# Attention normalised after a transposed output product, all of its low-half subtractions on VectorE, and keys and values in two groups of four heads

## The chip, the cores and the metric

The kernel runs on one core of one Trainium2 chip. The metric is device time in microseconds (us) for one execution of the whole program, eight images in sequence. Smaller is better.

## The reference

Four layers run on x of shape (8, 128, 64, 64) in float32. Two of them are touched:

```python
# layer 0: attention over the 4096 positions of an image
theta, phi, g = w_theta @ x, w_phi @ x, w_g @ x          # 64 x 4096 each
attn = softmax(theta^T phi, axis=-1)                     # 4096 x 4096
out  = w_last @ (attn g^T)^T + x                         # 128 x 4096
# layer 1: 3x3 convolution with dilation 3, FFT, channel attention, gate, inverse FFT (+ x)
# layer 2: 3x3 convolution, 2x up-sampling, leaky ReLU, 2x down-sampling
# layer 3: linear attention, 8 heads of 16 channels
k, v = layernorm(k) * kln_w + kln_b, layernorm(v) * vln_w + vln_b    # per head
kv = k^T v / 4096                                        # 16 x 16 per head
o  = q kv;  u = gelu(o1 (o + x));  out = gelu(o2 u + x)
```

## The kernel before

Everything is written by hand: each engine has its own instruction stream, ordered by semaphores. An outer loop runs over the eight images, and in it the stages follow each other: `prep` (theta, phi, g), the attention blocks, `conv1`, the FFT stages, `conv2`, the resampling, `keys_values`, `mlp`.

**Attention.** The 4096 queries are taken in 8 blocks of 512 (`BW`), the 4096 keys in 32 chunks of 128 (`MC`). Precision comes from splitting each factor into a high and a low half in the fast 32-bit matmul type, so a chunk costs TensorE (PE) five matmuls of 512 columns: two for the scores (L338, L339) and three for the output (L375 to L377). Beside them runs a pass for the *next* block's row maxima (`maxpass`, L326): 32 matmuls into two alternating PSUM banks, each followed by a VectorE (DVE) maximum (L932); they are laid into chunks 1 to 25 of a block, most chunks get one, every fourth or so gets two (`max_steps`). At chunk 27 (`ROW_STEP`) DVE gathers the maxima (`maxima`, L937 to L942) and PE turns them into a row (`rows`, L333).

In chunk i PE issues the scores of chunk i+3, then the maximum pass, then the output product of chunk i. For every chunk ScalarE (ACT) takes the exponential out of PSUM (L726), then copies it to the high half PH (L735), and then the low half PL = P - PH is formed: for even chunks on DVE (L969), for odd ones on GpSimd (POOL, L1252). P, PH and PL have four buffers each. DVE runs the subtraction of chunk i first and then the maxima of the chunk before (`MAX_LAG`).

The end of a block is worked off inside the next one. After chunk 1's exponential ACT copies the output with its sum row to Y (`save`, L718), waiting for the last output product; at chunk 2 (`Z_STEP`) PE runs two float32 matmuls of 512 columns (`finish`: L345 spreads the softmax sum over all partitions, L346 applies `wlast`); DVE takes four reciprocals of 128 columns (`quarter`, L954) at chunks 5 to 11 and one 512-wide product (`update`, L959) at 13; POOL adds it to X (`add`, L1245) at 17. The blocks are written as block 0, a hardware loop of three rounds over two blocks, and block 7; because the loop's column offset is a register, DVE copies the next block's theta to a fixed tile TA (L965), which the maximum pass uses as weights. Block 7 has no maximum pass; seven pieces of the padded image for layer 1 (`padded1`) are made in it instead. The last block's end is worked off in `conv1`.

**Keys and values.** For each of 16 groups of 256 positions, PE makes keys and values (L618), ACT squares (L872), DVE reduces, and normalises them in two instructions (L1159); `product` then does, for each 128 positions, one 128x129 float32 product (L626) and one 128x128 product with ones for column sums (L627). Each float32 matmul is two instructions in the trace. In the first groups `down_rows` (L607) of the resampling is interleaved. At the end DVE combines products, norm weights and biases in seven instructions (L1168 to L1178) and PE goes on to `wq` (L641).

Of the kernel before, what the change touches and what calls it, by code (L numbers as in the profile page):

```python
# [5 lines left out]
B, C, H, W = 8, 128, 64, 64  # L15
# [6 lines left out]
Z_STEP = 2  # L22
# [24 lines left out]
ORDER = [0, 4, 1, 5, 2, 6, 3, 7]  # L47
NGR = C // 2
# [13 lines left out]
def build(nc, T, out):  # L62
# [3 lines left out]
    with ctx:  # L66
# [14 lines left out]
        wlast, sumsel = sb("wlast", [CB, C]), sb("sumsel", [CB + 1, 128])  # L81
# [17 lines left out]
        wq, o1t, o2t = sb("wq", [C, C]), sb("o1t", [C, C]), sb("o2t", [C, C])  # L99
        lncol, lnrow, headm = sb("lncol", [C, 3]), sb("lnrow", [128, 2, C]), sb("headm", [C, C])  # L100
        KVm, MI, GTm, kvt = sb("KVm", [C, C]), sb("MI", [C, C]), sb("GTm", [C, C]), sb("kvt", [C, 2, C])
        kvn = sb("kvn", [128, 2, 2, 2 * C + 1])
        onesq = sb("onesq", [128, 128])
# [15 lines left out]
        TA, at = place("TA", at, [128, 2, BW], f32r)  # L119
# [6 lines left out]
        rec, at = place("rec", at, [128, BW])  # L126
        upd, at = place("upd", at, [128, BW])
# [75 lines left out]
        ta_ready, a_ready, a_used, mx_ready, row_ready, row_written = [sem(n) for n in ("ta_ready", "a_ready", "a_used", "mx_ready", "row_ready", "row_written")]  # L203
        s_ready, exp_done, ph_done, pl_even, pl_odd, pv_done, y_saved, z_ready, upd_ready, x1_done = [sem(n) for n in ("s_ready", "exp_done", "ph_done", "pl_even", "pl_odd", "pv_done", "y_saved", "z_ready", "upd_ready", "x1_done")]
# [20 lines left out]
        started = [t_done, pv_done, pl_even, pl_odd, z_ready, x1_done, a_ready, upd_ready, s1_done, y_done, z_done, s3_ready, s1_ready, o_done, *out_sem]  # L225
# [3 lines left out]
        def plain(engine):  # L229
            engine.nop(nofuse=True)  # L230

        weights = [(ident, "ident"), (wth2, "wth2"), (wph2, "wph2"), (wg, "wg"), (wlast, "wlast"), (sumsel, "sumsel"),
# [3 lines left out]
                   (o2t, "o2t"), (lncol, "lncol"), (lnrow, "lnrow"), (headm, "headm")]  # L236
# [31 lines left out]
        def blocks(engine, b, one):  # L268
            one(b, 0, 0)
            plain(engine)  # L270
            with engine.Fori(0, NB // 2 - 1) as j2:
                one(b, j2 * 2 + 1, 1)
                one(b, j2 * 2 + 2, 0)
            one(b, NB - 1, 1)

        def is_first(j):
            return isinstance(j, int) and j == 0

        def is_last(j):
            return isinstance(j, int) and j == NB - 1  # L280

        def columns(j):
            return slice(j * BW, (j + 1) * BW) if isinstance(j, int) else bass.ds(j * BW, BW)
# [3 lines left out]
        def _(pe):  # L287

            def prep(b):
                for k in range(NB):  # L290
# [5 lines left out]
                    if k == 1:  # L296
                        pe.wait_ge(ta_ready, b * NB + 1)
# [24 lines left out]
            def maxpass(g, par, s):  # L322
# [19 lines left out]
            def finish(g):  # L342
                pe.wait_ge(y_saved, g + 1)
                pe.wait_ge(upd_ready, g + START)
                pe.matmul(psQ[:, :], sumsel[:, :], Y[0:CB + 1, :], start=True, stop=True)  # L345
                pe.matmul(psZ[:, :], wlast[:, :], Y[0:CB, :], start=True, stop=True).then_inc(z_ready, 1)  # L346

            def one(b, j, par):  # L350
                g = b * NB + j
                for i in range(MC):
# [9 lines left out]
                    if i == Z_STEP and not is_first(j):  # L362
                        finish(g - 1)
                    if not is_last(j):
                        if i == 1:
                            pe.wait_ge(ta_ready, g + 2)
                            pe.wait_ge(a_used, (g + 1) * MC)
                        for s in max_steps(i):
                            maxpass(g + 1, 1 - par, s)
# [1035 lines left out]
```

## Time and profile before

| | us |
|---|---|
| median of 3 runs (6821.63 to 6826.19) | 6824.84 |
| the profiled execution, its own time | 6832.21 |
| span of that execution, first to last instruction | 6830.4 |
| one image, start to start | about 849 |
| of it: attention, about | 404 |
| a regular attention block (1 to 6) | 51.6 |

How to read the rows: PE is matmul, PEld its weight loads. A matmul's own duration includes its way through the array, so back-to-back ones overlap; what counts is the distance from one start to the next. A number in square brackets is idle time before an instruction, with what ended it. "PEclk" is the granted TensorE clock, 1.00 being 2.4 GHz and 0.50 being 1.2 GHz. The mean granted clock of this execution is 0.956. A row of a window gives its two ends and its length, then the busy time (and the count) of PE, PEld, DVE, ACT and POOL, then PEclk, the DMA engines' share and GB/s.

### The profile page before, as it was taken

The page shows a single profiled execution, that of the slowest core. Times are in us where ns is not written, and L with a number is a line of the kernel's source. Part 1 is how long each engine was busy: PE and PEld are TensorE (multiplying, and loading weights), DVE is VectorE, ACT ScalarE, POOL GpSimd, SP SyncE. Part 2 cuts the span into 40 slices and gives each one's busy share as a digit, 9 for nine tenths or more (in the row PEclk, how much of TensorE's full clock was granted, in tenths as well). Part 3 has the DMA queues.
Part 4 walks back from the last instruction along what each step waited for, and adds up shares of the span by engine and source line. Part 5 has one row for each costly group of instructions (what it writes and reads, how often), then busy time and mean ns, then how long its engine had stood idle before and what let it go on. Part 6 is the DMA issues. An engine that isn't in the chain of part 4 may idle for free.

```text
span 6830.4 us, 124417 instructions
## 1 busy us (share of the span) xinstructions
PE 6428.4 (94%) x37544; PEld 4768.3 (70%) x37544; DVE 4105.4 (60%) x7684; ACT 3938.8 (58%) x7171; POOL 2157.8 (32%) x2444
## 2 busy tenths in 40 slices
PE   7999999999999999999999999999999999999999
PEld 4667956679566885668856688566885668856688
DVE  6763667536675366754577545775457754577545
ACT  5774357643676436764367643676436764367643
POOL 3450234402344023440234402344023441234411
PEclk9999899999999999999899998999989999899998
DMA  0000000000000000000000000000000000000000
GB/s 26 0 0 1 0 26 0 0 1 0 26 0 0 1 0 26 0 0 1 2 24 0 0 1 7 19 0 0 1 8 18 0 1 1 15 11 0 1 1 13
DMA packets 22905, 40.45 MB, mean 6 GB/s; under 512 B 4100, under 2 KB 5900, under 8 KB 22540
## 3 DMA queue, kind: packets, MB, share of 16 engines
q1 hardware_dynamic: 22539, 35.78, 1.6%
q8 instruction: 206, 3.38, 0.2%
q14 instruction: 160, 1.30, 0.1%
HBM read 18.99 MB, written 16.78 MB: 5 GB/s over the span
## 4 chain that ended last, share of the span: by engine, by line
PE 40%; issue 31%; POOL 20%; DVE 5%; ACT 3%; DMA 1%; POOLq 1%; SPq 0%; DVEq 0%; ACTq 0%
POOL PL L1252 19%; PE bank L499 6%; PE bank L607 4%; PE bank L579 4%; PE bank L392 4%; PE bank L618 2%; PE bank L559 2%; PE bank L569 1%; DVE mx L932 1%; PE bank L412 1%; PE bank L467 1%; PE bank L404 1%; POOL X_sb L1245 1%; PE bank L560 1%; PE bank L561 1%
## 5 line engine op out<-in xcount | busy, mean ns | idle before, releaser
L1252 POOL TENSOR_TENSOR PL<-P,PH 128x512 fp32r<-128x512 f32 x1024 | 1396.0, 1363 | 1805.9 <-ACT PH L735 1805.9
L932 DVE TENSOR_REDUCE mx<-bank 128x1 f32<-128x512 f32 x2048 | 1343.0, 683 | 354.8 <-PE bank L326 332.0
L726 ACT ACTIVATE P<-bank 128x512 f32<-128x512 f32 x2048 | 1217.0, 594 | 517.6 <-PE bank L339 490.2
L735 ACT ACTIVATE PH<-P 128x512 fp32r<-128x512 f32 x2048 | 1293.3, 632 | 61.2
L969 DVE TENSOR_TENSOR PL<-P,PH 128x512 fp32r<-128x512 f32 x1024 | 914.4, 893 | 561.3 <-ACT PH L735 554.0
L326 PE MATMUL bank<-PhS,TA 128*128 128x512 f32 x2048 | 786.0, 416 | 107.2 <-DVE mx L932 76.7
L338 PE MATMUL bank<-ThH,PhS 128*128 (+1 forms) x2048 | 824.6, 403 | 39.7 <-ACT P L726 33.6
L375 PE MATMUL bank<-PH,gH 128*65 128x512 f32 x2048 | 823.8, 402 | 21.8 <-POOL PL L1252 17.4
L339 PE MATMUL bank<-ThL,PhA 66*128 (+1 forms) x2048 | 819.3, 400 | 0.0
L377 PE MATMUL bank<-PL,gH 128*65 128x512 f32 x2048 | 811.0, 396 | 0.0
L376 PE MATMUL bank<-PH,gL 128*65 128x512 f32 x2048 | 810.0, 396 | 0.0
L326 PEld LDWEIGHTS bank<-PhS,TA 128*128 128x128 f32 x2048 | 385.8, 190 | 358.7 <-DVE mx L932 243.5
L338 PEld LDWEIGHTS bank<-ThH,PhS 128*128 128x128 f32 x2048 | 390.5, 191 | 272.7 <-ACT P L726 72.6
L339 PEld LDWEIGHTS bank<-ThL,PhA 66*128 66x128 f32 x2048 | 391.1, 191 | 88.2
L375 PEld LDWEIGHTS bank<-PH,gH 128*65 128x65 f32 x2048 | 280.6, 137 | 230.7 <-DVE PL L969 86.1
L377 PEld LDWEIGHTS bank<-PL,gH 128*65 128x65 f32 x2048 | 278.5, 136 | 196.9 <-issue 2.8
L376 PEld LDWEIGHTS bank<-PH,gL 128*65 128x65 f32 x2048 | 280.2, 137 | 162.5 <-issue 2.8
L1324 POOL CAST XgH<-XhH 66x132 fp32r x512 | 208.7, 408 | 549.8 <-PE bank L561 433.0
L836 ACT ACTIVATE S1H<-bank 66x276 fp32r<-66x276 f32 x512 | 203.6, 398 | 275.8 <-PE bank L561 275.8
L579 PE MATMUL bank<-dnw_sb,Yt 128*69 128x64 f32 x4096 | 346.6, 228 | 4.5 <-DVE Yt L1108 4.5
L579 PEld LDWEIGHTS bank<-dnw_sb,Yt 128*69 128x69 f32 x4096 | 310.9, 142 | 16.5 <-DVE Yt L1108 5.8
L607 PE MATMUL bank<-dnm_sb,Z 69*128 69x64 f32 x2048 | 305.9, 324 | 4.1 <-DVE Z L1113 4.1
(238 smaller groups left out, 11325.0 us busy)
## 6 DMA issues: line engine op xcount, KB each, us to landing
X_sb<-x SPq DMA_DIRECT2D x64, 256.0 KB, 3.8
out<-oo SPq DMA_DIRECT2D x64, 256.0 KB, 2.9
w<-w SPq DMA_DIRECT2D x1, 576.0 KB
w<-w SPq DMA_DIRECT2D x1, 288.0 KB
wkv<-wkv SPq DMA_DIRECT2D x1, 128.0 KB
lnrow_sb<-lnrow SPq DMA_DIRECT2D x1, 128.0 KB
ident_sb<-ident SPq DMA_DIRECT2D x1, 64.0 KB
wth_sb<-wth SPq DMA_DIRECT2D x1, 64.0 KB
```

The source lines that it names most:

```text
L326: pe.matmul(psA[s % 2][:, :], TA[:, par, t * 128:(t + 1) * 128], PhS[:, k * BW:(k + 1) * BW], start=True, stop=True).then_inc(a_ready, 1)
L338: pe.matmul(psS[i % 2][:, :], PhS[:, i * 128:(i + 1) * 128], ThH[:, blk], start=True, stop=False)
L339: pe.matmul(psS[i % 2][:, :], PhA[:, i * 128:(i + 1) * 128], ThL[:, blk], start=False, stop=True).then_inc(s_ready, 1)
L375: pe.matmul(psY[par][0:CB + 1, :], gH[:, i, :], PH[:, i % 4, :], start=i == 0, stop=False)
L376: pe.matmul(psY[par][0:CB + 1, :], gL[:, i, :], PH[:, i % 4, :], start=False, stop=False)
L377: pe.matmul(psY[par][0:CB + 1, :], gH[:, i, :], PL[:, i % 4, :], start=False, stop=i == MC - 1).then_inc(pv_done, 1)
L579: last = pe.matmul(bank[6 + s][0:HK, (c * 2 + h) * W:(c * 2 + h + 1) * W], Yt[:, s, c * HU + h * HK:c * HU + (h + 1) * HK], dnw[:, :], sta ...
L726: act.activation(P[:, i % 4, :], psS[i % 2][:, :], ACT.Exp).then_inc(exp_done, 1)
L735: act.activation(PH[:, i % 4, :], P[:, i % 4, :], ACT.Copy).then_inc(ph_done, 1)
L932: v.reduce_max(mx8[:, t, k:k + 1], psA[s % 2][:, :], AX.X).then_inc(a_used, 1)
L969: v.tensor_tensor(PL[:, i % 4, :], P[:, i % 4, :], PH[:, i % 4, :].bitcast(f32), ALU.subtract).then_inc(pl_even, 1)
L1252: pool.tensor_tensor(PL[:, i % 4, :], P[:, i % 4, :], PH[:, i % 4, :].bitcast(f32), ALU.subtract).then_inc(pl_odd, 1)
```

## The change

- The eight blocks are written out, without the hardware loop; TA and its copies go, the maximum pass reads theta itself.
- All 32 low-half subtractions of a block are on DVE, none on POOL.
- `save` is after chunk 3's exponential. `finish` becomes `outputs` at chunk 5: four products of 129 columns, with Y as the weights, so that positions are on partitions and the softmax sum is one column of them. DVE takes reciprocals of four columns and scales (`scaled`, chunk 7); PE transposes back (`back`, chunk 9); DVE adds to X straight from PSUM (`add`, chunk 11).
- In layer 3 the heads are in two groups of four, each with a ones column: one 65x65 product per group and 128 positions in place of the 128x129 and the 128x128; DVE normalises 256 positions in one instruction; norm weights and biases are applied by two pairs of small matmuls with copies between.

```diff
-Z_STEP = 2
+SAVE_STEP, Z_STEP, SCALE_STEP, BACK_STEP, ADD_STEP = 3, 5, 7, 9, 11
         def blocks(engine, b, one):
-            one(b, 0, 0)
-            plain(engine)
-            with engine.Fori(0, NB // 2 - 1) as j2:
-                one(b, j2 * 2 + 1, 1)
-                one(b, j2 * 2 + 2, 0)
-            one(b, NB - 1, 1)
+            for j in range(NB):
+                one(b, j, j % 2)
+                plain(engine)
             # tensor
-                pe.matmul(psA[s % 2][:, :], TA[:, par, t * 128:(t + 1) * 128], PhS[:, k * BW:(k + 1) * BW],
+                pe.matmul(psA[s % 2][:, :], ThH[:, j * BW + t * 128:j * BW + (t + 1) * 128], PhS[:, k * BW:(k + 1) * BW],
-            def finish(g):
+            def outputs(g):
                 pe.wait_ge(y_saved, g + 1)
-                pe.wait_ge(upd_ready, g + START)
-                pe.matmul(psQ[:, :], sumsel[:, :], Y[0:CB + 1, :], start=True, stop=True)
-                pe.matmul(psZ[:, :], wlast[:, :], Y[0:CB, :], start=True, stop=True).then_inc(z_ready, 1)
+                pe.wait_ge(x1_done, g + START)
+                for t in range(4):
+                    last = pe.matmul((psZ, psQ)[t // 2][:, (t % 2) * ZW:(t % 2) * ZW + C + 1], Y[0:CB + 1, t * 128:(t + 1) * 128], wlast[:, :],
+                                     start=True, stop=True)
+                last.then_inc(z_ready, 1)
+            def back(g):
+                pe.wait_ge(zs_done, g + 1 + START)
+                for t in range(4):
+                    last = pe.transpose(psZ[:, t * 128:(t + 1) * 128], Zs[:, t, :], ident[:, :])
+                last.then_inc(zt_ready, 1)
@@ conv1
-                    if r == 2:
-                        finish(b * NB + (NB - 1))
+                    if r == 1:
+                        outputs(b * NB + (NB - 1))
+                    if r == 2:
+                        back(b * NB + (NB - 1))
@@ keys_values, product
-                        pe.matmul(bank[4][:, 0:C + 1], kvn[:, q % 2, s, 0:C], kvn[:, q % 2, s, C:2 * C + 1], start=first, stop=final)
-                        last = pe.matmul(bank[5][:, 0:C], onesq[:, :], kvn[:, q % 2, s, C:2 * C], start=first, stop=final)
+                        for h in range(2):
+                            last = pe.matmul(bank[4 + h][0:CH + 1, 0:CH + 1], kvn[:, q % 2, 4 * s + 2 * h, :], kvn[:, q % 2, 4 * s + 2 * h + 1, :],
+                                             start=q == 0 and s == 0, stop=q == NG3 - 1 and s == 1)
@@ keys_values, end: a pair of products with lnk, then one with lnv, then two accumulating ones with wq
             # scalar
-                    if i == 1 and not is_first(j):
+                    if i == SAVE_STEP and not is_first(j):
                         save(g - 1, 1 - par)
             # vector
+            def scaled(g):
+                v.wait_ge(z_ready, g + 1)
+                for h in range(2):
+                    last = v.reciprocal(rec[:, 2 * h:2 * h + 2], (psZ, psQ)[h][:, C:C + ZW + 1:ZW])
+                last.then_inc(rec_ready, 1)
+                v.wait_ge(rec_ready, g + 1)
+                for h in range(2):
+                    last = v.tensor_tensor(Zs[:, 2 * h:2 * h + 2, :], (psZ, psQ)[h][:, 0:2 * ZW].rearrange(...)[:, :, 0:C],
+                                           rep(rec[:, 2 * h:2 * h + 2], 2, C), ALU.mult)
+                last.then_inc(zs_done, 1)
+            def add(j, g):
+                v.wait_ge(zt_ready, g + 1)
+                v.tensor_tensor(X[:, columns(j)], psZ[:, :], X[:, columns(j)], ALU.add).then_inc(x1_done, 1)
-                    if i == 0 and not is_last(j):
-                        v.tensor_copy(TA[:, 1 - par, :], ThH[:, columns(j + 1)]).then_inc(ta_ready, 1)
-                    if i % 2 == 0:
-                        v.wait_ge(ph_done, g * MC + (i + 1))
-                        v.tensor_tensor(PL[:, i % 4, :], P[:, i % 4, :], PH[:, i % 4, :].bitcast(f32), ALU.subtract).then_inc(pl_even, 1)
+                    v.wait_ge(ph_done, g * MC + (i + 1))
+                    v.tensor_tensor(PL[:, i % 4, :], P[:, i % 4, :], PH[:, i % 4, :].bitcast(f32), ALU.subtract).then_inc(pl_done, 1)
-                    if not is_first(j) and i % 2 == 1 and 5 <= i < 13:
-                        quarter(g - 1, (i - 5) // 2)
-                    if i == 13 and not is_first(j):
-                        update(g - 1)
+                    if i == SCALE_STEP and not is_first(j):
+                        scaled(g - 1)
+                    if i == ADD_STEP and not is_first(j):
+                        add(j - 1, g - 1)
             # gpsimd
-                for i in range(1, MC, 2):
-                    pool.wait_ge(ph_done, g * MC + (i + 1))
-                    pool.tensor_tensor(PL[:, i % 4, :], P[:, i % 4, :], PH[:, i % 4, :].bitcast(f32), ALU.subtract).then_inc(pl_odd, 1)
-                    if i == 17 and not is_first(j):
-                        add(j - 1, g - 1)
```

## Rows read from the trace of the kernel before

**Rows 1.** The page: span and part 1, busy time of each engine.
```profile
span 6830.4 us, 124417 instructions
PE 6428.4 (94%) x37544; PEld 4768.3 (70%) x37544; DVE 4105.4 (60%) x7684; ACT 3938.8 (58%) x7171; POOL 2157.8 (32%) x2444
```

**Rows 2.** Windows of the second image: regular block, block 7, conv1, two in layer 3.
```profile
1080.90:1132.60 51.70, 49.53 (x206) 31.76 (x205) 38.71 (x58) 39.86 (x67) 22.98 (x17) 1.00 0.00 0
1287.40:1329.00 41.60, 38.77 (x158) 23.48 (x157) 20.94 (x27) 37.41 (x69) 23.05 (x17) 1.00 0.00 1
1329.00:1366.20 37.20, 36.81 (x149) 27.35 (x147) 9.46 (x13) 10.91 (x16) 20.89 (x8) 1.00 0.00 1
...
1629.70:1650.20 20.50, 20.50 (x91) 19.78 (x89) 1.38 (x2) 1.79 (x3) 0.00 (x0) 0.50 0.00 0
...
1646.50:1705.30 58.80, 55.87 (x353) 51.65 (x353) 29.30 (x83) 14.63 (x36) 0.00 (x0) 0.88 0.00 1
```

**Rows 3.** Timeline of PE in that block: start, duration, line, count [idle before].
```profile
1081.16 0.40 PE L376 MATMUL bank<-PH,gL 128*65 128x512 f32 x1
1081.39 0.40 PE L377 MATMUL bank<-PL,gH 128*65 128x512 f32 x1
1082.39 0.50 PE L338 MATMUL bank<-ThH,PhS 128*128 x1 [0.60 <-ACT P L726]
...
1084.55 1.02 PE L345 MATMUL bank<-Y,sumsel_sb 65*128 65x512 f32 x2
...
1086.56 0.50 PE L326 MATMUL bank<-PhS,TA 128*128 128x512 f32 x1
...
1095.49 0.39 PE L326 MATMUL bank<-PhS,TA 128*128 128x512 f32 x1
1096.52 0.50 PE L326 MATMUL bank<-PhS,TA 128*128 128x512 f32 x1 [0.64 <-DVE mx L932]
...
1102.19 0.40 PE L339 MATMUL bank<-ThL,PhA 66*128 x1
1103.45 0.50 PE L326 MATMUL bank<-PhS,TA 128*128 128x512 f32 x1 [0.86 <-DVE mx L932]
...
1125.74 1.03 PE L333 MATMUL bank<-ident_sb,mxHL 128*2 128x128 f32 x8
```

**Rows 4.** Timeline of ACT at the start of that block.
```profile
1080.74 0.59 ACT L718 ACTIVATE Y<-bank 65x512 f32<-65x512 f32 x1 [1.21 <-PE bank L377]
```

**Rows 5.** Lines of DVE in that block: busy us, mean ns | idle before.
```profile
L932 DVE TENSOR_REDUCE mx<-bank 128x1 f32<-128x512 f32 x32 | 21.1, 683 | 5.9 <-PE bank L326 5.5
L969 DVE TENSOR_TENSOR PL<-P,PH 128x512 fp32r<-128x512 f32 x16 | 14.4, 902 | 6.9 <-ACT PH L735 6.8
```

**Rows 6.** Timeline of DVE later in that block.
```profile
1113.80 1.74 DVE L969 TENSOR_TENSOR PL<-P,PH 128x512 fp32r<-128x512 f32 x1
...
1116.66 0.68 DVE L969 TENSOR_TENSOR PL<-P,PH 128x512 fp32r<-128x512 f32 x1
1117.26 0.68 DVE L932 TENSOR_REDUCE mx<-bank 128x1 f32<-128x512 f32 x1
```

**Rows 7.** Timeline of POOL at the same place.
```profile
1113.70 1.29 POOL L1252 TENSOR_TENSOR PL<-P,PH 128x512 fp32r<-128x512 f32 x1 [1.45 <-ACT PH L735]
```

**Rows 8.** Instructions of line 1053 in layer 1: min/median/max ns.
```profile
L1053 DVE TENSOR_TENSOR PL<-X_sb,PH x64: 692/694/697, 590.3 to 6550.0; 128x512 fp32r<-128x512 f32 x64
```

**Rows 9.** Timeline in keys and values, first image.
```profile
815.64 0.39 PE L626 MATMUL bank<-kvn_sb 128*128 128x129 f32 x2
...
815.86 0.39 PE L627 MATMUL bank<-kvn_sb,onesq_sb 128*128 128x128 f32 x2
...
817.96 0.49 PE L626 MATMUL bank<-kvn_sb 128*128 128x129 f32 x2 [0.27 <-DVE kvn_sb L1159]
```

**Rows 10.** Timeline in the FFT stage, second image: small float32 matmuls.
```profile
1368.69 7.48 PE L404 MATMUL bank<-eyecg_sb,Fc 128*64 128x68 f32 x117 [2.34 <-ACT Fc L742]
```

**Rows 11.** Timeline at the end of keys and values, first image.
```profile
858.46 0.79 PE L641 MATMUL bank<-wq_sb,KVm_sb 128*128 128x128 f32 x2 [2.13 <-DVE KVm_sb L1178]
```

More of the change, by code:

```diff
@@ L47 @@
 ORDER = [0, 4, 1, 5, 2, 6, 3, 7]
+CH, HG = C // 2, 4
 NGR = C // 2
@@ L639, in keys_values @@
                         product(q - 3)
+                pe.wait_ge(kv_step, 4 * b + 1)
+                for h in range(2):
+                    last = pe.matmul(bank[6][0:CH + 1, h * CH:(h + 1) * CH], kvt[:, h, :], lnk[:, h, :], start=True, stop=True)
+                last.then_inc(kv_step, 1)
+                pe.wait_ge(kv_step, 4 * b + 3)
+                for h in range(2):
+                    last = pe.matmul(bank[7][0:CH, h * CH:(h + 1) * CH], kvt[:, 2 + h, 0:CH], lnv[:, h, :], start=True, stop=True)
+                last.then_inc(kv_step, 1)
                 pe.wait_ge(kvm_done, b + 1)
-                pe.matmul(bank[0][:, 0:C], KVm[:, :], wq[:, :], start=True, stop=True).then_inc(m_ready, 1)
+                for h in range(2):
+                    last = pe.matmul(bank[0][:, 0:C], KVm[:, h, :], wq[:, h, :], start=h == 0, stop=h == 1)
+                last.then_inc(m_ready, 1)
                 pe.wait_ge(mi_done, b + 1)
@@ L988, in layer1 @@
                     if r == 0:
-                        for q in range(4):
-                            quarter(b * NB + (NB - 1), q)
-                        update(b * NB + (NB - 1))
+                        scaled(b * NB + (NB - 1))
+                    if r == 1:
+                        add(NB - 1, b * NB + (NB - 1))
                     if r == 2:
@@ L1288, in _ @@
                 zeros((PH1, PL1), DIL, zero1)
-                blocks(pool, b, one)
-                pool.wait_ge(x1_done, (b + 1) * NB + START)
                 pool.wait_ge(c1_ready, b * NB + 1)
@@ L1335, in host @@
     z["wg"] = np.asarray(inp["L0_conv_w_g"]).T
-    z["wlast"] = np.asarray(inp["L0_conv_w_last"]).T
-    s = np.zeros((CB + 1, 128), np.float32)
-    s[CB] = 1
-    z["sumsel"] = s
+    t = np.concatenate([np.asarray(inp["L0_conv_w_last"]).T, np.zeros((CB, 1), np.float32)], 1)
+    s = np.zeros((1, C + 1), np.float32)
+    s[0, C] = 1
+    z["wlast"] = np.concatenate([t, s], 0)
     z["ident"] = np.eye(128, dtype=np.float32)
@@ L1383, in host @@
     qkv = g("L3_conv_qkv_w").reshape(HEADS, 3, HD, C)
-    z["wq"] = qkv[:, 0].reshape(C, C)
-    z["wkv"] = np.concatenate([qkv[:, 1].reshape(C, C), qkv[:, 2].reshape(C, C)], 0).T
+    z["wq"] = qkv[:, 0].reshape(2, CH, C).transpose(1, 0, 2)
+    z["wkv"] = np.concatenate([qkv[4 * h:4 * h + 4, t].reshape(CH, C) for h in range(2) for t in (1, 2)], 0).T
     z["o1t"], z["o2t"] = g("L3_conv_o1_w").T, g("L3_conv_o2_w").T
-    z["lncol"] = np.stack([g("L3_conv_kln_w").reshape(C), g("L3_conv_kln_b").reshape(C), np.zeros(C, np.float32)], 1)
-    z["lnrow"] = np.broadcast_to(np.stack([g("L3_conv_vln_w").reshape(C), g("L3_conv_vln_b").reshape(C)]), (128, 2, C))
-    z["headm"] = np.kron(np.eye(HEADS), np.ones((HD, HD))) / N
+    for name, part in (("lnk", "k"), ("lnv", "v")):
+        w, bias = [g(f"L3_conv_{part}ln_{n}").reshape(2, CH) for n in "wb"]
+        z[name] = np.stack([np.concatenate([np.diag(w[h]), bias[h][None]], 0) for h in range(2)], 1)
+    z["headm"] = np.stack([np.kron(np.eye(HG), np.ones((HD, HD))) / N] * 2, 1)
     return {k: np.ascontiguousarray(v, dtype=np.float32) for k, v in z.items()}
```

101 lines of the change are left out of this document (39 added, 62 removed).

## The prediction, made before the changed kernel was run

> **What bounds the kernel now.** I read the page first: PE is busy 94% of the span, the others 60% or less [rows 1]. That is an average, so the windows come next. Attention is about 404 of an image's 849 us, and six of its eight blocks are the same 51.6 us [rows 2]. In such a block PE is busy 49.5 us, but busy includes the way through the array, so I go by starts: back-to-back 512-column matmuls start 0.233 us apart (1081.16 to 1081.39 [rows 3]; 0.233 is the median gap of the block). A block has 160 for scores and outputs and 32 for maxima: 192 x 0.233 = 44.7. The finish takes 1084.55 to 1086.56 = 2.0, the row of maxima about 0.9 (1.03 with its pipe) [rows 3]. That makes 47.6 of necessary PE time, and 4.0 us in which PE issues nothing.
>
> The timeline shows where they are. PE stops 0.77 (1081.39 to 1082.39, less a pace) for an exponential that is late because ACT stood 1.21 in the save, waiting for the previous block's last product [rows 3, 4]. It stops 0.80 and 1.03 for maxima [rows 3]: DVE is behind there. The remaining 1.4 are short waits, which I don't show singly. So PE bounds a block and DVE disturbs it; ACT, busy 39.9 of 51.7, does not [rows 2].
>
> DVE's delay has one visible source. Its subtraction takes 902 ns on average [rows 5], yet single ones take 0.68 and 1.74; the long one (1113.80) starts 0.1 us after a POOL subtraction (1113.70, 1.29 long) and ends after it [rows 6, 7]. The same shape on DVE in layer 1, where POOL does nothing, takes 692 to 697 ns in all 64 cases [rows 8].
>
> **The change, part by part.**
>
> *Subtractions.* DVE gets 16 more per block. The trace has none of these with POOL silent in attention, so bounds: 0.68 to 0.69 [rows 6, 8] and 0.90 [rows 5]. I take 0.69, since no GpSimd work is left in the blocks. With overlap the next instruction starts 0.60 later (1116.66 to 1117.26) [rows 6]; a maximum likewise costs 0.60 after a maximum (0.68 less the same 0.08). The Trainium skill, page "SBUF — State Buffer", section "SBUF: two separate sides", says that a DVE operation with two SBUF inputs and a GpSimd operation reading SBUF take an exclusive lock, and the loser waits out the whole instruction; by that rule all 32 cost the short duration, and by the mean of the row they cost the long one, which is rival 1.
>
> DVE's load then, where maxima are due (chunks 1 to 25): 25 x 0.60 + 32 x 0.60 = 34.2, plus scaling and the add. The add is as wide as a subtraction, 0.6. Scaling has no row: two 256-wide products and two reciprocals of two columns are no less than one 512-wide step (0.6) and no more than two and a bit (1.4); I take 1.1, since four short instructions have four starts. Together 35.9. PE there: (125 + 32) x 0.233 = 36.6 plus 1.3 (next paragraph) = 37.9. DVE fits, 2 us below PE. In the other chunks PE needs 5 x 0.233 = 1.17 each and DVE 0.6.
>
> *Block end.* Removed: 2.0 of float32 matmuls, four long reciprocals, the theta copy. Added: four products of 129 columns, two instructions each, at 0.11 a piece (L626, two in 0.22) [rows 9] = 0.9, and four transposes at the same 0.11 = 0.4: 1.3. The save moves behind chunk 3, where the last product is long done: its 0.77 goes. The stops of 0.80 and 1.03 go with the reciprocals and the POOL collisions.
>
> *New waits.* Scaling stands in DVE's queue at chunk 7, in front of chunk 8's subtraction and chunk 7's maximum. Stepping: DVE ends chunk 6's maximum 1.45 after PE starts chunk 6 (three matmuls 0.7, some 0.15 to hand over, 0.6), scaling to 2.55, subtraction to 3.15, maximum to 3.75; PE wants that maximum for the second pass of chunk 8 (a double one) at 3.5. I put 0.45 with the latency. At chunk 27 the gathering of maxima now stands behind a subtraction that POOL had before, 0.6 of DVE in front of the row; PE has other work for part of it: 0.3 (0 to 0.6). Of the small waits I leave half, 0.7.
>
> New block: 44.7 + 1.3 + 0.9 + 0.45 + 0.3 + 0.7 = 48.3, that is -3.3; with no waits left 46.9 (-4.7), with the old 4.0 of waits 50.9 (-0.7). Six blocks: -19.8 (-28 to -4).
>
> *Block 0* has no block end; only small waits go: -0.4 (-1.4 to 0). *Block 7* has no maxima: PE needs 160 x 0.233 + 1.3 = 38.6 of today's 41.6 [rows 2]; its last subtraction is on DVE (0.69) and not on POOL (1.29). ACT, busy 37.4 there, is close, so -2.4 (-3.0 to -1). *conv1* is PE-bound (36.8 of 37.2) [rows 2]: 2.0 becomes 1.3, -0.7; the chain of the last 512 columns to the padded image has until the seventh of conv1's eight steps, so its order costs nothing; were that cover gone, about 1 us per image.
>
> *Loop written out, TA removed:* no time of its own. The block shown begins with the loop's jump, and its one stop there is the save's [rows 3, 4]. The first maximum pass of an image waits for phi anyway, so the theta copy on POOL was not last there.
>
> *Layer 3.* Per 256 positions eight product instructions at 0.11 [rows 9] become eight with 64-column weights and 65 columns. The nearest row, 64-column weights with 68 columns, gives 7.48/117 = 0.064 [rows 10]. So 0.88 becomes 0.51, 16 x 0.37 = 5.9 per image at most. But every second product already waits for DVE (0.27 idle at 817.96) [rows 9], and a shorter one before it only lengthens that: half counts, 3.0. One normalising instruction for two saves 0.08 on that chain, together 0.6. At the end PE stood 2.13 for DVE's seven steps [rows 11]; now copy, matmul pair, copy, matmul pair, mask. A matmul hop is about 0.8 [rows 11], a DVE step 2.13/7 = 0.3: five DVE steps and two hops are 3.1, so +0.9. Sum -2.7 (-5.9 to +2).
>
> Per image: -19.8 - 0.4 - 2.4 - 0.7 - 2.7 = -26.0. Eight images: -208. The profiled execution would be 6832.2 - 208 = 6624; the median of runs lies 7.4 below that execution, so **6617 us**. Its own range, by the bounds: the low ends sum to -39 per image (-310), of which I take nine tenths, 6540; above, halfway from -26 to the sum of the high ends (-4), -15 per image, 6705.
>
> **The rivals.**
>
> 1. *DVE becomes the bound.* The subtraction stays at 0.90, pace 0.82: chunks 1 to 25 need 25 x 0.82 + 32 x 0.60 + 1.7 = 41.4, the other seven 8.2 + 0.9, block 50.5, -1.1. Six blocks -6.6, block 0 nothing, the rest -5.8: -12.4 x 8 = -99, **6726**. For it: 902 is the mean of this very line. Against it: rows 8, and that the long ones come beside POOL. A variant ends slower: at about 0.98 a block is 52.4 and all is eaten up.
>
> 2. *The waits only move.* In-order queues hand them round, a block keeps 4.0 of stops: -0.7 x 6, with block 7 at -1, conv1 at -0.7 and layer 3 at +2, is -3.9 per image, -31, **6794**. For it: DVE would be at 95% of PE where maxima are due.
>
> 3. *The clock falls in keys and values, and the result is slower.* That stage runs at a mean granted clock of 0.88, and a stretch of 20.5 us at its start runs at 0.50 although PE is busy all of it, with small matmuls (L607) [rows 2]. The change makes the products there small too. If the whole stage were granted 0.50: PE's 55.9 less 5.9, times 0.88/0.50, is 88, plus 2.9 idle, 91 instead of 58.8: +32 per image against -23.3 elsewhere, +70 in all, **6895**. It decides from +23 per image, a mean clock of about 0.55. Against it: L404's equally small products follow each other 0.064 apart, the pace of the full clock [rows 10], and the stage's mean is nearer to 1 than to 0.5.
>
> The Trainium skill, "TensorE: Matmul & The Clock Gate", section "What's actually happening", says that the halved clock is the default and that recent activity of PE releases it; by that rule the smaller products here speak against the change. It fits the trace only in part, since PE was busy all through the 0.50 stretch.
>
> **How the numbers follow.** Forecast 0.76, rival 1 0.12 (and 0.02 for its slow variant), rival 2 0.06, rival 3 0.04. The range takes in the forecast's own and rival 1: 6540 to 6740. This kernel's measurement tells about 0.2% (14 us) from no change; 6794 is 0.45% faster, but as an end of its case it may as well come out the same. Faster: 0.76 + 0.12 + half of 0.06 = 0.91; same 0.04 with a little of the others; slower 0.05.
>
> **What would show it.** Right: block starts about 48.3 apart, DVE's subtraction near 0.69 with no tail to 1.7, no PE stop at the block start, short stops at chunk 8 and before the row at chunk 27; the float32 products of the block end 1.3 together; layer 3's products near 0.064 apart. Wrong: subtractions at 0.8 or more with POOL silent; PE stopping at each double pass; a longer low-clock stretch in keys and values; a gap between blocks, from code that is no longer a loop.

## The result, and the profile after

| | before | after |
|---|---|---|
| median of runs, us | 6825.17 (6821.63 to 6826.19) | **6586.85** (6582.99 to 6594.78) |
| the profiled execution, its own time / span | 6832.21 / 6830.4 | 6585.78 / 6583.9 |
| mean granted clock of that execution | 0.956 | 0.952 |

The ratio is 0.9653 (95% interval 0.9636 to 0.967): 3.5% faster, 238 us. The prediction was 6617, with 6540 to 6740 as its range.

Where they come from, by stage, in the two profiled executions, which lie 246 us apart and not 238. The first two columns are the mean distance between the first PE starts of two stages, the difference is summed over eight images; "expected" is the prediction's term times eight.

| stage | before, us per image | after | difference, 8 images | expected |
|---|---|---|---|---|
| block 0 | 48.30 | 47.35 | -7.6 | -3.2 |
| blocks 1 to 6 | 309.68 | 285.79 | -191.2 | -158 |
| block 7 | 41.58 | 38.16 | -27.4 | -19.2 |
| conv1 | 39.72 | 38.28 | -11.6 | -5.6 |
| layer 3 (first L602 to the end of the image) | 102.50 | 100.69 | -14.5 | -21.6 |
| all the rest | 308.2 | 308.9 | +6.4 | 0 |

The code of "all the rest" is the same before and after, but for the theta copy in `prep`. Summed over the images these stages differ by up to 14 us among the runs below that leave them alone, so the 6.4 tell nothing.

The page of after: busy time by engine, and the chain that ended last.

```profile
PE 6281.3 (95%) x38136; PEld 4808.4 (73%) x38136; DVE 4316.1 (66%) x8507; ACT 3928.1 (60%) x7171; POOL 673.6 (10%) x1348
...
PE 83%; DVE 8%; issue 4%; ACT 4%; DMA 1%; SPq 0%; DVEq 0%; ACTq 0%; POOL 0%; POOLq 0%
```

POOL went from 2157.8 us [rows 1] to 673.6, DVE from 60% to 66%, and PE holds 83% of the chain. One regular block, block 7 and conv1 of the second image, as in [rows 2] (ends and length, then busy PE, PEld, DVE, ACT, POOL, then PEclk, DMA share, GB/s):

```profile
993.08:1040.66 47.58, 47.37 (x214) 32.82 (x212) 42.12 (x73) 39.66 (x67) 0.00 (x0) 1.00 0.00 1
1231.25:1269.40 38.15, 37.59 (x165) 24.40 (x164) 25.68 (x42) 35.98 (x67) 0.00 (x0) 1.00 0.01 2
1269.40:1305.60 36.20, 35.96 (x157) 28.17 (x155) 6.97 (x13) 11.12 (x17) 19.73 (x8) 1.00 0.00 0
```

The block took 51.70 and takes 47.58; PE has nothing under way for 0.2 us of it, where it was 2.2. The timeline of PE in this block shows each term of the prediction's sum:

```profile
993.54 0.40 PE L370 MATMUL bank<-PL,gH 128*65 128x512 f32 x1
993.78 0.40 PE L324 MATMUL bank<-ThH,PhS 128*128 128x512 f32 x1
...
1000.03 1.06 PE L332 MATMUL bank<-wlast_sb,Y 65*128 65x129 f32 x8
1000.84 0.48 PE L312 MATMUL bank<-PhS,ThH 128*128 128x512 f32 x1
...
1005.11 1.01 PE L312 MATMUL bank<-PhS,ThH 128*128 128x512 f32 x2
1005.96 0.39 PE L368 MATMUL bank<-PH,gH 128*65 128x512 f32 x1
...
1007.12 0.60 PE L339 MATMUL bank<-ident_sb,Zs 128*128 128x128 f32 x4
1007.47 0.48 PE L312 MATMUL bank<-PhS,ThH 128*128 128x512 f32 x1
...
1033.35 0.40 PE L325 MATMUL bank<-ThL,PhA 66*128 66x512 f32 x1
1033.84 1.03 PE L319 MATMUL bank<-ident_sb,mxHL 128*2 128x128 f32 x8
1034.80 0.45 PE L368 MATMUL bank<-PH,gH 128*65 128x512 f32 x1
```

Read by starts: at the block start the next score follows 0.24 after the last output product, where [rows 3] had 1.00. The eight output instructions take 0.81, the four transposes 0.35. At chunk 8 two maximum products take 0.85 where two paces are 0.47: a stop of 0.38. Before the row of maxima 0.49 pass instead of a pace: a stop of 0.26. The row takes 0.96. DVE in the same block, around the scaling:

```profile
1002.75 0.69 DVE L937 TENSOR_REDUCE mx<-bank 128x1 f32<-128x512 f32 x1
1003.35 0.23 DVE L960 RECIPROCAL rec<-bank 128x2 f32<-128x2 f32 x2
1003.61 0.76 DVE L964 TENSOR_TENSOR Zs<-bank,rec 128x256 f32<-128x256 f32 x2
1004.29 0.68 DVE L976 TENSOR_TENSOR PL<-P,PH 128x512 fp32r<-128x512 f32 x1
1004.89 0.68 DVE L937 TENSOR_REDUCE mx<-bank 128x1 f32<-128x512 f32 x1
```

and the line of the subtraction on the page, all 2048 of the execution (busy us, mean ns):

```profile
L976 DVE TENSOR_TENSOR PL<-P,PH 128x512 fp32r<-128x512 f32 x2048 | 1395.9, 684 | 320.6 <-ACT PH L740 318.6
```

The longest of the 2048 takes 0.695: there is no tail like the 1.74 of [rows 6]. The scaling, 1003.35 to 1004.29, is 0.94.

### The profile page after: what moved, and what is told of

Same layout as the page of the kernel before. It is cut to its first block, busy times and chain, and to the rows that moved or that the text cites. A ratio compares the mean times of both kernels' runs of the same rounds, so it can differ in the third digit from the quotient of the medians.

```text
span 6583.9 us, 120957 instructions
## 1 busy us (share of the span) xinstructions
PE 6281.3 (95%) x38136; PEld 4808.4 (73%) x38136; DVE 4316.1 (66%) x8507; ACT 3928.1 (60%) x7171; POOL 673.6 (10%) x1348
## 4 chain that ended last, share of the span: by engine, by line
PE 83%; DVE 8%; issue 4%; ACT 4%; DMA 1%; SPq 0%; DVEq 0%; ACTq 0%; POOL 0%; POOLq 0%
PE bank L312 7%; PE bank L324 7%; PE bank L325 7%; PE bank L368 7%; PE bank L494 7%; PE bank L370 7%; PE bank L369 7%; PE bank L602 5%; PE bank L387 4%; PE bank L574 4%; DVE mx L937 3%; PE bank L613 2%; PE bank L554 2%; PE bank L564 1%; PE bank L399 1%
## 5 line engine op out<-in xcount | busy, mean ns | idle before, releaser
L976 DVE TENSOR_TENSOR PL<-P,PH 128x512 fp32r<-128x512 f32 x2048 | 1395.9, 684 | 320.6 <-ACT PH L740 318.6
L937 DVE TENSOR_REDUCE mx<-bank 128x1 f32<-128x512 f32 x2048 | 1362.3, 686 | 141.8 <-PE bank L312 86.9
L312 PE MATMUL bank<-PhS,ThH 128*128 128x512 f32 x2048 | 787.1, 417 | 41.6 <-DVE PhS L926 28.2
L324 PE MATMUL bank<-ThH,PhS 128*128 128x512 f32 x2048 | 820.2, 401 | 6.6 <-ACT ThL L712 6.2
L325 PE MATMUL bank<-ThL,PhA 66*128 66x512 f32 x2048 | 819.6, 400 | 0.0
L312 PEld LDWEIGHTS bank<-PhS,ThH 128*128 128x128 f32 x2048 | 386.4, 191 | 244.4 <-DVE mx L937 167.9
L1273 POOL MEMSET Fc<- 64x4096 f32 x8 | 28.1, 3515 | 3092.7 <-PE bank L387 3092.7
L602 PE MATMUL bank<-dnm_sb,Z 69*128 69x64 f32 x2048 | 326.2, 337 | 4.1 <-DVE Z L1120 4.1
L602 PEld LDWEIGHTS bank<-dnm_sb,Z 69*128 69x128 f32 x2048 | 321.9, 252 | 5.9 <-DVE Z L1120 5.2
```

Of the source, the lines that this page charges most:

```text
L312: pe.matmul(psA[s % 2][:, :], ThH[:, j * BW + t * 128:j * BW + (t + 1) * 128], PhS[:, k * BW:(k + 1) * BW], start=True, stop=True).then_in ...
L324: pe.matmul(psS[i % 2][:, :], PhS[:, i * 128:(i + 1) * 128], ThH[:, blk], start=True, stop=False)
L325: pe.matmul(psS[i % 2][:, :], PhA[:, i * 128:(i + 1) * 128], ThL[:, blk], start=False, stop=True).then_inc(s_ready, 1)
L602: last = pe.matmul(bank[p % 2][:, s * H:(s + 1) * H], Z[:, h, 8 * ORDER[p] + s, :], dnm[:, h, :], start=h == 0, stop=h == 1)
L937: v.reduce_max(mx8[:, t, k:k + 1], psA[s % 2][:, :], AX.X).then_inc(a_used, 1)
L976: v.tensor_tensor(PL[:, i % 4, :], P[:, i % 4, :], PH[:, i % 4, :].bitcast(f32), ALU.subtract).then_inc(pl_done, 1)
```

## The experiments

Each was timed beside the kernel before on the same chip; ratios are to that one. A block is the distance between the first output products of two regular blocks of the second image. The edits are shown shortened: "..." and words in brackets stand for code that is left out, and a line that begins with # tells what the code does.

**1. The new block end alone.** Before, with save, outputs, scaling, transposes and add as in the change. Odd subtractions stay on POOL; the loop, TA and layer 3 stay.

```diff
+SAVE_STEP, Z_STEP, SCALE_STEP, BACK_STEP, ADD_STEP = 3, 5, 7, 9, 11
-    finish(g - 1) ... quarter(g - 1, k) ... update(g - 1) ... POOL: add(j - 1, g - 1)
+    outputs(g - 1) ... scaled(g - 1) ... back(g - 1) ... DVE: add(j - 1, g - 1)
```

> The kernel before with the new end of a block alone (save at chunk 3, four transposed products, scaling on four columns, transpose back, add on VectorE); the odd subtractions stay on GpSimd, the loop and layer 3 stay. Theory (the stops came from VectorE's reciprocals and the save, and GpSimd's subtractions only made single subtractions long): 0.77 of the save, 0.8 of float32 products and about 1.4 of the 1.83 us of stops at maxima go; a block takes 48.5 to 49.0, about 6700. Rival (the collisions with GpSimd alone delay VectorE): only 0.77 and 0.8 go, block 50.0, about 6760.

Measured: 6711.38, ratio 0.9824 (0.9808 to 0.984), a block of 49.71. That lies between the two expectations. Of the 1.9 that the block gained, 1.6 are the save (0.77) and the shorter products (0.84); the stops at maxima are hardly better. Subtractions of DVE and of POOL at the same time (start, duration):

```profile
1021.19 1.40 DVE L986 TENSOR_TENSOR PL<-P,PH 128x512 fp32r<-128x512 f32 x1
...
1028.22 1.75 DVE L986 TENSOR_TENSOR PL<-P,PH 128x512 fp32r<-128x512 f32 x1
...
1020.75 1.30 POOL L1265 TENSOR_TENSOR PL<-P,PH 128x512 fp32r<-128x512 f32 x1 [2.63 <-ACT PH L746]
...
1028.12 1.30 POOL L1265 TENSOR_TENSOR PL<-P,PH 128x512 fp32r<-128x512 f32 x1 [3.29 <-ACT PH L746]
```

and the two places in that block where PE stands for the maximum right behind each of them:

```profile
1023.25 0.50 PE L327 MATMUL bank<-PhS,TA 128*128 128x512 f32 x1 [0.85 <-DVE mx L943]
...
1030.62 0.50 PE L327 MATMUL bank<-PhS,TA 128*128 128x512 f32 x1 [0.87 <-DVE mx L943]
```

So stops like those of [rows 3] are still there, without any long reciprocal. A short step of the new block end stands ahead of each long subtraction, the scaling (0.94) and the add (0.68); but the kernel after has the same two steps without POOL's subtractions, and its longest such stop is 0.38. The collisions make the difference.

**2. All subtractions on DVE alone.** Before, with the old block end and its four reciprocals.

```diff
-                    if i % 2 == 0:
+                    # every chunk
-    POOL: for i in range(1, MC, 2): PL of the odd chunks
```

> The kernel before with all subtractions on VectorE, nothing else changed; GpSimd keeps the one add per block. Theory: VectorE has 34.2 + four reciprocals at 0.87 + update 0.6 + theta copy 0.4 = 38.7 where TensorE has 38.6, so it is the bound in chunks 5 to 13, the save's 0.77 stays: block 50.5 to 51.5, 6760 to 6825. Rival (collisions alone are the cause): the two stops of 1.83 and the small waits go, block 48.8, about 6700.

Measured: 6828.39, ratio 0.9996 (0.9987 to 1.0006): no change, just above the range of the theory. The subtraction is short at once, yet the block takes 51.93. The lines of DVE in it (busy us, mean ns), and one of the places among the reciprocals where PE stands for a maximum:

```profile
L968 DVE TENSOR_TENSOR PL<-P,PH 128x512 fp32r<-128x512 f32 x32 | 22.0, 691 | 4.7 <-ACT PH L735 4.6
L932 DVE TENSOR_REDUCE mx<-bank 128x1 f32<-128x512 f32 x32 | 21.3, 682 | 2.5 <-PE bank L326 2.0
L954 DVE RECIPROCAL rec<-bank 128x128 f32<-128x128 f32 x4 | 3.8, 946 | 0.0
```

```profile
1039.82 0.50 PE L326 MATMUL bank<-PhS,TA 128*128 128x512 f32 x1 [0.78 <-DVE mx L932]
```

Four reciprocals of 0.946 come in eight chunks, as much time as five and a half subtractions. In that stretch (1034.4 to 1045.6) DVE has no idle time: it is the bound, as expected of this kernel, although no subtraction in it is slow. The zero is a balance. Per image the six regular blocks became 1.9 us longer in all, while block 0, which has no reciprocals, became 1.2 shorter and block 7, which has no maxima, 1.05.

**3. Both together**, still with the hardware loop, TA and the old layer 3.

> The kernel before with two parts of the change together: the new block end and all subtractions on VectorE. The hardware loop, TA and the old layer 3 stay. One part alone gave 6711 (-117), the other alone 6828 (0). Theory (the parts need each other: the moved subtractions fit on VectorE only once the four reciprocals are gone, and the block end is rid of all its stops only once the collisions are): about 6600, that is some 110 us more than the sum of the two; regular blocks 47.6 to 47.9. Rival (each part is worth what it gave alone, and the rest came with the written-out blocks): about 6711, blocks 49.7.

Measured: 6586.46, ratio 0.964 (0.9626 to 0.9653), a block of 47.59. One part alone gave 117 us, the other none, the two together 245. They need each other, and with them the whole gain is there, within the interval.

**4. The loop written out alone.**

```diff
-            with engine.Fori(0, NB // 2 - 1) as j2: ...
+            for j in range(NB): one(b, j, j % 2); plain(engine)
```

> The kernel before with the eight blocks written out in place of the hardware loop, nothing else changed. Theory: no time of its own, 6825 within 5 us, block starts 51.6 apart. Rivals: jumps had a hidden cost, 3 per image of about 0.5 us, so 10 to 15 us faster; or straight code costs 0.25 us at one place per image as one block in the changed kernel shows (47.85 for 47.6), 2 us slower.

Measured: 6825.52, ratio 0.9993 (0.9984 to 1.0003). Nothing, although the instruction queues fetched more (6.35 MB against 4.68 on the pages).

**5. After with the old layer 3.** `product`, the normalisation and the end of `keys_values` are those of before.

> The changed kernel with layer 3's keys and values as before (128x129 and 128x128 products, two normalising instructions, the seven-step end). By the prediction's term of 2.7 us per image: 6587 + 21.6 = 6609. By the stages of the two traces (keys and values 13.6, mlp 4.6 shorter): 6605. Rival, that the smaller products lower TensorE's clock and give back what they save: 6587 to 6592.

Measured: 6597.11, ratio 0.9654 (0.9637 to 0.967). By the ratio on its own chip that is the time of after (0.9653); by the medians 10 us more. The 21.6 expected of layer 3 are not there. The traces say how much is: in the six kernels traced with the old layer 3 it takes 811 to 828 us of the execution (mean 821), in the six with the new one and no filler 806 to 816 (mean 812), so it gained some 10. Experiments 10 and 11 go on from this.

**6. A POOL subtraction put beside DVE's.** After, with a POOL instruction for each odd chunk that works on constants; nothing reads its result.

```diff
+                for i in range(1, MC, 2):
+                    pool.wait_ge(ph_done, g * MC + (i + 1))
+                    pool.tensor_tensor(spare, w3H (512 columns), w3L (512 columns), ALU.subtract)
```

> The kernel after, with a GpSimd subtraction of two 128x512 constants added for each odd chunk of attention, right behind that chunk's PH; its result goes to a spare tile that nothing reads, so the computed outputs are the same. All 32 subtractions of a block stay on VectorE, as in the kernel after. Theory (VectorE's long subtractions come from a GpSimd instruction that reads SBUF beside them): VectorE's subtraction goes from a mean of 684 ns to 0.85-1.05 us with single ones of 1.3-1.8, VectorE's work in chunks 1 to 25 rises from about 36 to over 40 us against 38 for TensorE, regular blocks 50-53 us instead of 47.6, total 6700-6850. Rival (the price of the old share was the work that GpSimd did late, not what it did to VectorE): the subtractions stay at 0.68-0.72, total 6580-6600.

Measured: 6836.22, ratio 1.0012 (1.0003 to 1.0022). The whole gain is gone, and the block takes 51.59. DVE's line in it, and one collision in the timelines of DVE and POOL with what it does to PE:

```profile
L978 DVE TENSOR_TENSOR PL<-P,PH 128x512 fp32r<-128x512 f32 x32 | 29.4, 922 | 1.7 <-ACT PH L742 1.6
```

```profile
1034.06 1.78 DVE L978 TENSOR_TENSOR PL<-P,PH 128x512 fp32r<-128x512 f32 x1
...
1034.00 1.29 POOL L1252 TENSOR_TENSOR spare_sb<-w3H_sb,w3L_sb 128x512 f32<-128x512 f32 x1 [1.01 <-ACT PH L742]
...
1036.51 0.49 PE L314 MATMUL bank<-PhS,ThH 128*128 128x512 f32 x1 [1.11 <-DVE mx L939]
```

The POOL instruction shares no data with DVE's, and neither waits for the other; only their time is shared. The one that starts 0.06 later ends 0.55 after the other has ended, nearly its own length; PE stands 1.11 for the maximum behind it.

**7. A POOL memset in the same place**, of about the same length, which reads no SBUF.

```diff
+                    pool.memset(spare (1408 columns), 0.0)
```

> The kernel after, with a GpSimd memset of a spare 128x1408 tile added for each odd chunk at the same place: GpSimd is about as busy as with the subtraction of constants, but reads no SBUF. The tile is read by nothing, so the outputs are the same. Theory (it is the reading of SBUF that holds VectorE's two-input operation up): subtractions stay at 0.68-0.72, total 6580-6600. Rival (any GpSimd access to SBUF holds VectorE up): subtractions 0.85-1.05 us, blocks 50-53 us, total 6700-6850, as in the run with the subtraction.

Measured: 6589.2, ratio 0.9651 (0.9635 to 0.9667), a block of 47.56: the time of after.

```profile
1001.76 0.68 DVE L978 TENSOR_TENSOR PL<-P,PH 128x512 fp32r<-128x512 f32 x1
...
1001.08 1.27 POOL L1252 MEMSET spare_sb<- 128x1408 f32 x1 [1.03 <-ACT PH L742]
```

POOL is nearly as busy (20.67 us of the block, against 23.96 in experiment 6), and DVE doesn't notice: the longest of its 2048 subtractions is 0.695. The two runs differ by 247 us. So neither the time that POOL is busy nor its writing holds DVE up; what is left is its reading of SBUF, or its being arithmetic, which no run here tells apart. The Trainium skill, "SBUF — State Buffer", section "SBUF: two separate sides", says that a DVE operation with two SBUF inputs and a GpSimd operation that reads SBUF exclude each other; these two runs agree with it.

**8. The save back at chunk 1.**

```diff
-SAVE_STEP ... = 3
+SAVE_STEP ... = 1
```

> The kernel after, with the save of the output put back behind chunk 1's exponential (SAVE_STEP 1 instead of 3). Theory: ScalarE again waits for the last output product of the block before, TensorE stops about 0.77 us at each of the 7 block starts of an image, 56 x 0.77 = 43 us, total about 6630. Rival (the stop only takes over time that is lost a few chunks later anyway, at chunk 8): under 15 us, 6587-6602.

Measured: 6636.08, ratio 0.9722 (0.9705 to 0.9738), 49 us more than after. The old stop is back:

```profile
994.65 0.59 ACT L723 ACTIVATE Y<-bank 65x512 f32<-65x512 f32 x1 [1.27 <-PE bank L370]
...
995.38 0.40 PE L370 MATMUL bank<-PL,gH 128*65 128x512 f32 x1
996.29 0.50 PE L324 MATMUL bank<-ThH,PhS 128*128 128x512 f32 x1 [0.52 <-ACT P L731]
```

0.91 from start to start, 0.68 over a pace (the 0.23 from one matmul to the next). The first matmul after a stop is followed 0.34 later, 0.1 more than a pace; with such restarts the block is 0.82 longer (48.40). Block 7, which has no maximum pass, is 1.34 longer.

**9. The scaling in two halves**, at chunks 6 and 9, and the maximum pass ending a chunk earlier.

```diff
-SCALE_STEP, BACK_STEP, ADD_STEP = 7, 9, 11
+SCALE_STEP, BACK_STEP, ADD_STEP = (6, 9), 11, 13
-            lo, hi = 1, ROW_STEP - MAX_LAG
+            lo, hi = 1, ROW_STEP - MAX_LAG - 1
```

> The kernel after, with the scaling in two halves (two columns of reciprocals and one product of 256 each) at chunks 6 and 9, the transposes at 11, the add at 13, and the maximum pass ending one chunk earlier. Theory: the stop of 0.28-0.4 us at chunk 8 and that of 0.26 before the row at chunk 27 go, up to 0.65 us for each of 48 blocks, -15 to -31 us, total 6555-6572. Rival (VectorE has so little to spare in chunks 1 to 25 that a denser maximum pass, or each half, stops TensorE elsewhere): within 10 us of 6587, or longer.

Measured: 6587.33, ratio 0.9645 (0.9629 to 0.9661): the rival's time. A block is 0.09 shorter (0.14 in the mean of all 48). The stop before the row falls from 0.26 to 0.10, but the denser maximum pass stops PE at other chunks (0.36 between two maximum products, and 0.46 instead of 0.23 ahead of one).

**10. Wide products among the small ones of `down_rows`.** After, with three products of constants per call (512, 384 and 256 columns) into columns that the call then overwrites.

```diff
+                    if s in (0, 2, 4):
+                        pe.matmul(bank[p % 2][:, s * H:8 * H], w3H ..., w3H ..., start=True, stop=True)
```

> The kernel after, with three wide products of constants (512, 384 and 256 columns, fast 32-bit type) put among the sixteen small ones of each call of down_rows (L602); they write columns of the same bank that the small ones overwrite, so the outputs are the same. In the kernel after, the 96 small instructions at the start of this stage take 0.20 us each, 19.4 us at a granted clock of 0.50 with TensorE busy throughout; the filler is 8 x 1152 columns per image, 4.2 us at 0.233 per 512 columns, 8.4 at the half clock. Theory (it is the kind of work, many short products behind as many weight loads, during which the full clock is not granted, and wide products bring it back): the start of the stage goes from 19 to about 13 us per image, later low-clock stretches shrink too, 5 to 10 us per image less, total 6505-6550. Rival (the clock falls here for another reason): the filler costs its 4 to 8 us per image, total 6610-6650.

Measured: 6620.28, ratio 0.9696 (0.9679 to 0.9714), 33 us more. From the first small product to the first keys and values 21.8 us pass instead of 19.2, at the same granted clock (in after, then here; PEclk is the number behind POOL's):

```profile
1568.60:1587.80 19.20, 19.18 (x97) 19.18 (x97) 2.18 (x2) 0.60 (x1) 0.00 (x0) 0.54 0.00 1
```

```profile
1566.50:1588.30 21.80, 21.78 (x106) 21.55 (x106) 2.18 (x2) 0.60 (x1) 0.00 (x0) 0.54 0.00 1
```

The theory fell for this stretch: the wide products cost their own time and the clock stayed. What holds it at the lower level there is open. Five of the eight calls come later, among the keys and values, and there this run's granted clock is higher than in after, 0.88 against 0.83:

```profile
1588.30:1646.30 58.00, 53.05 (x368) 47.31 (x368) 28.00 (x67) 14.63 (x36) 0.00 (x0) 0.88 0.00 1
```

**11. One wide product ahead of each group of keys and values.**

```diff
+                    pe.matmul(psT[q % 4][:, :], w3H ..., w3H ..., start=True, stop=True)
                     for s in range(2): ... keys and values of the group
```

> The kernel after, with one wide product of constants (512 columns, fast 32-bit type) ahead of each group of keys and values (16 per image, in the bank that the group overwrites; outputs the same). Filler 16 x 0.233 = 3.7 us per image at the full clock, 7.5 at half. In the kernel after, the stage has 34 to 38 us at the half clock per image, in the one before 27 to 33. Theory (the smaller products of layer 3 cost some of the clock, and wide ones give it back): under 30 us at the half clock in the stage, total 6560-6590. Rival (the products of keys and values have nothing to do with the clock): half-clock time unchanged, total 6590-6640, less where TensorE has idle time to take the filler.

Measured: 6589.26, ratio 0.9657 (0.9638 to 0.9676). Here the clock does answer. The stage from the first keys and values to the last product, second image, of after, of experiment 3 (old layer 3) and of this run:

```profile
1587.80:1645.00 57.20, 52.82 (x353) 46.78 (x352) 28.28 (x69) 14.63 (x36) 0.00 (x0) 0.83 0.00 1
```

```profile
1584.30:1641.70 57.40, 54.80 (x353) 50.50 (x352) 29.37 (x83) 14.62 (x36) 0.00 (x0) 0.91 0.00 1
```

```profile
1584.50:1639.80 55.30, 50.36 (x368) 46.17 (x366) 28.37 (x68) 14.33 (x36) 0.00 (x0) 0.91 0.00 1
```

PEclk is 0.83, 0.91 and 0.91. Over the eight images its mean is 0.84 in after, 0.90 in experiment 3 and 0.89 here, as it is 0.88 in experiment 10; the stage's mean length, from its first start to the start of the last product, is 57.3, 57.8 and 55.8. Of the six kernels traced with the old layer 3 none has a mean under 0.87, and of the six with the new one and no filler none is over 0.84. Neither run tells whether the fillers raise the clock by their width or only by the work that they add. The total doesn't gain: per image, the way from the last product to `mlp` became 0.9 us longer, `down_rows` 0.5, and `mlp` and the next `prep` 0.4 each.

**12. Another layout of the maximum pass.** After, with the chunks that get two maxima moved away from the scaling.

```diff
-            # two maxima in chunks 4, 8, 11, 15, 18, 22, 25
+            first = lambda c: (c - lo) + sum(c > x for x in (2, 5, 12, 14, 17, 20, 23))
```

> The kernel after, with the maximum pass laid out otherwise: chunks with two maxima are 2, 5, 12, 14, 17, 20 and 23 in place of 4, 8, 11, 15, 18, 22 and 25, so that none follows the scaling of chunk 7. Theory: the stops behind the scaling (0.28 at chunk 8 and some 0.2 in short ones after it) go, up to 0.45 us for each of 48 blocks, total 6565-6580. Rival (VectorE is behind after the scaling whatever follows, and stops TensorE a few chunks later by as much): 6582-6595.

Measured: **6556.22** (6552.01 to 6558.49), ratio 0.9598 (0.9585 to 0.9611): 30 us faster than experiment 3 on the same chip, and faster than after, whose interval begins at 0.9636. The window of its block, and PE's weight loads waiting for maxima in it, in this run and then in after (total us, times, longest):

```profile
984.75:1031.79 47.04, 47.04 (x214) 32.75 (x212) 41.62 (x73) 39.63 (x67) 0.00 (x0) 1.00 0.00 1
```

```profile
PEld bank L313 <- DVE mx L938: 0.4, 2, 0.2
```

```profile
PEld bank L312 <- DVE mx L937: 0.8, 2, 0.6
```

The same work in another order, 0.54 us less in this block and 0.59 in the mean of all 48, which is 28.5 us: the stop behind the scaling doesn't merely move. It beats both kernels.

## Why the prediction held, and where its terms were off

*What bounds the kernel, and DVE's long subtractions: right, and shown.* The step from rows 6 to 8 to "no GpSimd work, so 0.69" was an inference from one pair of instructions and a line of another layer. Experiment 6 makes the long ones again out of nothing but a POOL subtraction on other data, and experiment 7 takes them away with POOL nearly as busy. The subtraction measured 0.684.

*The load of DVE: right in being one sum.* The prediction weighed scaling, add, subtractions and maxima together against PE's 37.9. Experiments 1 and 2 show why that had to be: each source of delay alone is enough to keep PE's stops at maxima in a regular block, so taking one away while the other stays brings 117 us, most of them from the save and the shorter products, or 0. A cost worked out edit by edit would have been wrong by more than 100.

*The block, 48.3 expected, 47.6 measured: the small waits were over-sized.* With the numbers of the timeline above: 192 x 0.2325 = 44.6; outputs and transposes 1.16 (expected 1.3); the row 0.96 (0.9); the stop at chunk 8 0.38 (0.45); the stop before the row 0.26 (0.3); what is left is 0.2, where the prediction kept 0.7 because "of the small waits I leave half". Hence -4.0 per block and not -3.3, 48 times 0.7, that is 33 us, a little more than the whole error of the median. The halved waits were a choice with no row behind it. That they hung on the same two delays of DVE and went with them is likely, but no run takes them one by one. The other terms were off by up to 8 us each, in both directions, and nearly cancelled; that was luck.

*The save: right.* 0.77 expected, 0.82 per block by experiment 8. Its other price was not foreseen: without a maximum pass (block 7) it is 1.34. *Block 0*, -0.95 instead of -0.4: it has no block end, and the moved subtractions alone bring it (-1.2 in experiment 2). *Block 7*, -3.4 instead of -2.4, is past the prediction's own low end of -3.0, and the step that failed is a count. It took 160 products, but the scores of the first four chunks are issued before the stretch begins, and 152 lie in it: 152 x 0.2325 + 1.16 = 36.5 us that PE needs, and not 38.6. It takes 38.16, with some 1.7 of waits, so ACT, busy 35.98 there, didn't hold it at 39. *conv1*: -1.45 instead of -0.7. The block end is 1.16 for a `finish` of 2.0, which makes 0.84. Most of what remains is a stop of 0.55 in the kernel before that the prediction didn't see:

```profile
1339.69 3.39 DVE L954 RECIPROCAL rec<-bank 128x128 f32<-128x128 f32 x4 [4.92 <-PE bank L346]
...
1344.54 0.48 PE L392 MATMUL bank<-PH,w1s_sb 128*128 128x512 f32 x1 [0.39 <-DVE c1s L987]
```

PE waits there for a sum of conv1 (c1s) that stands in DVE's queue behind the four long reciprocals. They are gone, and so is the stop.

*Loop written out: right*, 0 (experiment 4, and experiment 3 against after).

*Layer 3: the mechanism was half right, the size wrong.* Expected -21.6, and by the medians of experiments 3 and 5 between 0 and -10, by the traces of twelve kernels about -10. The products did become cheaper, and most of it was spent again in two ways. First the wait that the prediction had halved the gain for:

```profile
1599.00 0.69 PE L621 MATMUL bank<-kvn_sb 128*65 128x65 f32 x8 [0.88 <-DVE kvn_sb L1165]
```

It was 0.27 in [rows 9]. Over this stage, in the second image, PE's idle time ahead of the products is 4.1 us in after and 2.6 in experiment 3. Second the clock: PE's busy time times the granted clock, a rough estimate of its work, is 52.82 x 0.83 = 43.8 in after and 54.80 x 0.91 = 49.9 in experiment 3. The 6.1 between them is close to the 5.9 that the prediction worked out for the products. At the lower clock it shows as only 2.0 us of busy time. The end of the stage, priced at +0.9, cost nothing:

```profile
1645.24 0.45 PE L637 MATMUL bank<-lnk_sb,kvt_sb 65*65 65x64 f32 x4 [0.45 <-DVE kvt_sb L1174]
1646.07 0.45 PE L641 MATMUL bank<-lnv_sb,kvt_sb 65*64 65x64 f32 x4 [0.38 <-DVE kvt_sb L1176]
1646.95 0.71 PE L645 MATMUL bank<-wq_sb,KVm_sb 64*128 64x128 f32 x4 [0.44 <-DVE KVm_sb L1179]
```

From the last product instruction to `wq` the starts are 2.4 us apart, as before; three waits of 0.4 replace the one of 2.13 [rows 11].

*The rivals.* Rival 1 is a real mechanism, removed and not absent: with the long subtractions back (0.92, experiment 6) the block is 51.6, where the prediction priced 0.90 at 50.5. The mean hides that they come as 0.68 or as up to 1.78, and behind the long one shown PE stands 1.11 us at once. Rival 2 did not come about, though experiments 2 and 9 are cases of it. Rival 3 did in small: the stage's mean clock fell from 0.88 [rows 2] to 0.83 (0.84 over all images), far from the 0.55 from which it would decide. That the smaller products are what lowers it is supported by experiments 10 and 11, where wide ones in the stage bring 0.88 and 0.89 back; experiment 10 also warns that the same cure does nothing 20 us earlier, so the cause is not settled.

*The range.* Nine tenths of -310 is -279, so by its own words the low end is about 6546 and not 6540. Nothing hangs on it.

## What to carry to other kernels

Where two engines feed a third that has little to spare, add up all that stands in the feeder's queue in the stretch in question: removing one of two delays may bring little or nothing, and the second then brings the rest. Before giving GpSimd a share of VectorE's work, look at the spread of VectorE's durations beside it, not at their mean. Once a queue fits, where its bursts stand is the next thing to try: moving the double steps away from the scaling brought another 30 us without any change of work.

## What the runs showed of the hardware that was not expected

- A POOL memset of 1.27 us and a POOL subtraction of 1.29 us look alike in busy time and differ by 247 us in the kernel (6589.2 and 6836.22): the first leaves a VectorE subtraction at 0.68, the second makes it up to 1.78.
- In keys and values the float32 products of 65 columns start 0.06 apart and cost PE, by the estimate above, 6 us less work per image, but the stage's granted clock is lower with them, 0.83 against 0.89 in the means of six kernels each. One 512-column product per group, 16 per image, brings it back and the stage is 1.5 us shorter, with more work in it.
- Three wide products per call among the small ones of `down_rows` left the granted clock of that stretch as it was (0.54), with PE busy throughout. What decides the clock there is open.
